# The attend matmuls of all eight heads issued in one run, in the step after the graph's scores

### Which function is being tuned?

```python
# layer 0, one head:
weight = adj * jnp.exp(einsum('bqd,bkd->bqk', query, keyt))
weight = weight / jnp.sum(weight, axis=2, keepdims=True)
x = _layernorm(x + einsum('bqk,bkd->bqd', weight, value))
# layer 1, eight heads:
scores = jnp.einsum('bhqd,bhkd->bhqk', q, k) * SCALE
scores = scores * (adj + adj)
attn = jax.nn.softmax(scores, axis=-1)
ctx = jnp.einsum('bhqk,bhkd->bhqd', attn, v)
x = _layernorm(x + (jnp.einsum('bse,fe->bsf', ctx, Wo) + bo))
```

### What does the change do?

The two calls `attend(t, 0)` and `attend(tail, 1)` become one, `attend(tail)`, which runs the 16 matmul calls of both groups for the graph before. It stands between the x1 transposes and transpose:2. VectorE's wait on oT_full counts one signal per graph instead of two. The matmuls, their operands and their order within a group are as before.

```diff
 TENSOR_ORDER:
 transpose:0
 scores:0 v1
 scores:1 transpose:1 g
-scores:2 x1T transpose:2 attend_last r
+scores:2 x1T attend transpose:2 r
 scores:3 q
 scores:4 transpose:3 s0
 scores:5 k transpose:4 v0 transpose:5
 scores:6 y p0T
-scores:7 transpose:6 transpose:7 xT attend_first a0
+scores:7 transpose:6 transpose:7 xT a0
...
-            def attend(g, group):
-                last = (group + 1) * PER_GROUP
-                pe.wait_ge(pT_by_act, g.count(n_act, act_pt_before[last]))
-                if last > act_pt_before[last]:
-                    pe.wait_ge(pT_by_dve, g.count(n_dve, last - act_pt_before[last]))
-                if group == 0:
-                    pe.wait_ge(v1_done, g.count())
-                    if (g + (-1)).started:
-                        pe.wait_ge(oT_done, (g + (-1)).count())
-                for k in range(C):
-                    for r in range(PER_GROUP):
-                        h = group * PER_GROUP + r
-                        mm = nc.tensor.matmul(oT_ps[HD * r:HD * r + HD, group, :], v1_sb[g.parity][:, k, h * HD:(h + 1) * HD],
-                                              pT_sb[h][:, k, :], start=(k == 0), stop=(k == C - 1), tile_position=(0, HD * r))
+            def attend(g):
+                pe.wait_ge(pT_by_act, g.count(n_act))
+                pe.wait_ge(pT_by_dve, g.count(n_dve))
+                pe.wait_ge(v1_done, g.count())
+                if (g + (-1)).started:
+                    pe.wait_ge(oT_done, (g + (-1)).count())
+                for group in range(GROUPS):
+                    for k in range(C):
+                        for r in range(PER_GROUP):
+                            h = group * PER_GROUP + r
+                            mm = nc.tensor.matmul(oT_ps[HD * r:HD * r + HD, group, :], v1_sb[g.parity][:, k, h * HD:(h + 1) * HD],
+                                                  pT_sb[h][:, k, :], start=(k == 0), stop=(k == C - 1), tile_position=(0, HD * r))
                 mm.then_inc(oT_full, 1)
...
-                          "attend_first": (t, lambda: attend(t, 0)), "attend_last": (tail, lambda: attend(tail, 1))}
+                          "attend": (tail, lambda: attend(tail))}
...
                     dve.wait_ge(r_done, tail.count())
-                    dve.wait_ge(oT_full, tail.count(GROUPS))
+                    dve.wait_ge(oT_full, tail.count())
```

### Where does the old version spend its time?

How to read it: one execution, slowest core, us unless ns; L and a number is a source line. 1 busy time by engine, 2 the same in 40 slices (tenths; PEclk the granted TensorE clock), 3 DMA queues, 4 the chain that set the end, 5 groups by cost and what they waited for, 6 DMA issues and landing times.

```text
span 753.6 us, 22516 instructions
## 1 busy us (share of the span) xinstructions
PE 703.3 (93%) x6192; PEld 635.2 (84%) x6192; DVE 645.7 (86%) x2289; ACT 563.9 (75%) x1677; POOL 318.5 (42%) x711
## 2 busy tenths in 40 slices
PE   6789999999999999999999999999999999999783
PEld 6778898888889988888898888889888888988661
DVE  1788989999998999999899999989999999999761
ACT  2457888777778887777878777788878778788672
POOL 1123533454454345545434454543445454344433
PEclk9999999999999999999999999999999999999997
DMA  5166555546665454666555456655545665554440
GB/s 167 43 155 155 130 136 142 138 130 162 167 156 127 129 138 130 155 167 163 129 126 138 130 149 167 167 127 132 138 130 141 167 167 131 133 139 100 122 117 29
DMA packets 79445, 103.06 MB, mean 137 GB/s; under 512 B 11840, under 2 KB 46656, under 8 KB 79424
## 3 DMA queue, kind: packets, MB, share of 16 engines
q1 hardware_dynamic: 78608, 102.28, 53.7%
q10 hardware_dynamic: 816, 0.53, 0.2%
HBM read 27.27 MB, written 8.39 MB: 47 GB/s over the span
## 4 chain that ended last, share of the span: by engine, by line
PE 42%; DVE 17%; ACT 13%; issue 13%; POOL 11%; DMA 1%; SPq 1%; POOLq 1%; DVEq 1%; ACTq 0%
PE work L491 20%; PE pT_ps L500 7%; ACT probs L725 5%; POOL rstd L411 5%; PE oT_ps L570 4%; DVE masked L853 4%; DVE x L974 4%; PE work L500 4%; PE score_ps L587 3%; POOL out L423 3%; PE work L646 3%; ACT pT L732 2%; ACT parts L769 1%; ACT p L779 1%; DVE p0T_lo L834 1%
## 5 line engine op out<-in xcount | busy, mean ns | idle before, releaser
L725 ACT ACTIVATE probs<-masked,neg_max 128x256 f32<-128x256 f32 x512 | 257.2, 509 | 81.8 <-POOL neg_max L431 61.6
L431 POOL TENSOR_SCALAR neg_max<-row_max 128x2 f32<-128x2 f32 x256 | 56.1, 219 | 369.5 <-DVE row_max L853 362.2
L853 DVE CUSTOM_DVE_ANT_0 masked<-score_ps,adj_heads 128x256 f32<-128x256 f32 x512 | 195.2, 419 | 10.1 <-PE score_ps L587 6.1
L500 PE MATMUL pT_ps<-ident,probs 128*128 128x128 f32 x1024 | 149.6, 273 | 1.8 <-ACT probs L725 1.0
L500 PEld LDWEIGHTS pT_ps<-ident,probs 128*128 128x128 f32 x1024 | 116.8, 140 | 4.9 <-issue 1.2
L587 PE MATMUL score_ps<-stacks 128*128 128x256 f32 x512 | 113.6, 304 | 2.8 <-DMA stacks<-parts 2.7
L732 ACT COPY pT<-pT_ps 128x512 f32<-128x512 f32 x192 | 114.2, 595 | 2.6 <-PE pT_ps L500 2.5
L725 ACT ACTIVATION_READ_ACCUMULATOR probs<-masked,neg_max 128x1 f32 x512 | 100.0, 195 | 0.0
L587 PEld LDWEIGHTS score_ps<-stacks 128*128 128x128 f32 x512 | 78.4, 191 | 3.7 <-DMA stacks<-parts 2.5
L500 PE MATMUL work<-ident,x 128*128 128x128 f32 x256 | 47.6, 289 | 27.4 <-DVE x L974 22.0
L570 PE MATMUL oT_ps<-pT,v 128*32 128x256 f32 x1024 | 69.2, 388 | 0.7 <-ACT pT L732 0.7
(11 more groups left out here) (130 smaller groups left out, 2215.1 us busy)
## 6 DMA issues: line engine op xcount, KB each, us to landing
stacks<-parts SPq DMA_DIRECT2D x512, 128.0 KB, 2.3
x<-in_x SPq DMA_DIRECT2D x32, 256.0 KB, 2.8
adj_front<-in_adj SPq DMA_DIRECT2D x32, 256.0 KB, 3.0
adj_heads<-in_adj SPq DMA_DIRECT2D x32, 256.0 KB, 3.4
out_x<-out SPq DMA_DIRECT2D x32, 256.0 KB, 2.3
wk_sb<-in_L_gnn_Wk_w ACTq DMA_DIRECT2D x1, 256.0 KB, 4.0
wq_sb<-in_L_gnn_Wq_w SPq DMA_DIRECT2D x1, 256.0 KB, 4.3
wv_sb<-in_L_gnn_Wv_w ACTq DMA_DIRECT2D x1, 256.0 KB, 5.1
```

The costliest lines, as they stand in the source:

```text
L431: nc.gpsimd.tensor_scalar(neg_max[:, h, :], row_max[:, h, :], -SCALE, 0.0, ALU.mult, ALU.add).then_inc(neg_max_done, 1)
L500: mm = nc.tensor.transpose(dst[:, a, c * P:(c + 1) * P], src[:, c, a * P:(a + 1) * P], ident[:])
L725: nc.scalar.activation(probs[h % RING][:, c, :], masked[h % RING][:, c, :], ACT.Exp, bias=neg_max[:, h, c:c + 1], scale=SCALE, accum_out=r ...
L853: nc.vector.tensor_tensor_reduce(masked[h % RING][:, c, :], score_ps[h % 2][:, c, :], adj_heads[g.parity][:, c, :], 1.0, LOWEST, ALU.mult, ...
```

### What were the times without the change?

| | before |
|---|---|
| time, median of 3 runs | 751.64 us (751.32 to 753.8) |
| span of the profiled execution | 753.6 us |
| mean granted TensorE clock | 0.989 of full |
| busy PE / DVE / ACT / POOL | 93% / 86% / 75% / 42% |
| attend matmuls (oT_ps, L570), all graphs | 69.2 us busy, 1024 records |
| their share of the chain that ended last | 4% |
| TensorE's idle time ahead of transposes of x and x1 | 27.4 us, of which 22.0 until DVE x L974 |

### What did the forecast say?

The prediction took a loop through three engines, not TensorE's sum of work, to bound the kernel near the change. +30 us less 3 us gave +27 us, from 751.6 to 779 us, range 762 to 787 us.

### What happened to the run time?

The kernel now needs 3.6% more time.

| | before | after |
|---|---|---|
| time, median | 751.87 us (751.32 to 753.8, 4 runs) | 779.16 us (775.81 to 785.93, 4 runs) |
| ratio to before | 1 | 1.0364 (95%: 1.0304 to 1.0425) |
| span of the profiled execution | 753.6 us | 778.8 us |
| TensorE busy / VectorE busy | 703.3 / 645.7 us | 712.6 / 644.2 us |
| mean granted TensorE clock | 0.989 | 0.987 |

The kernel became slower by 27.3 us with the same matmuls. From the page of the changed kernel: the span, the busy time of each engine (share of the span, instructions), the chain that ended last, and the attend group.

A forecast was written before the change was run, and what follows sets the result against it.

The forecast's parts named there:

- a loop through three engines: Near the change: TensorE's x1 transposes wait for VectorE's normalisation, which waits for GpSimd's rstd; 0.6 us in each step.
- Where it leaves, little on the path gets shorter: Ahead of a0: a0 up to 0.8 us earlier, VectorE's 0.48 us wait ahead of h0 gone, but the chain runs beside that.
- Where the group arrives, everything is on the chain: Between the x1 transposes and r: q, s0, k and y start 1.0 us later, VectorE and ScalarE work behind them.
- The two terms, +30 and -3 us: 1.0 us in some 30 steps where the group arrives; 3 us off for earlier a0 and h0 statistics helping rstd.
- TensorE comes earlier to the x1 transposes and waits longer there: At the x1 transposes: time TensorE saves where the group leaves becomes waiting; no size given.
- The way to an end that is not slower: h0's statistics, 0.48 us earlier, hold rstd; about 0.5 us slack behind q; about 751 us; chance within 0.3% 0.07.

### Why was the prediction right?

The main cause, shown: the change puts a second attend group between the x1 transposes and q, on a stretch of TensorE alone that stands on the loop which sets the length of a step. With that group's matmuls left out of the changed kernel it takes 752.13 us, the time of the kernel before; with the last group issued twice in the kernel before, behind the x1 transposes, that kernel takes 779.95 us against 779.16 us of the change.

- **Bound "by a loop through three engines and not by TensorE's sum of work": right, with one engine more.** The chain passes ScalarE too, in the changed kernel for 17% of the span. TensorE was busy for 93% of the span, and yet leaving 8 matmuls a graph out of the kernel before changed nothing (753.4 us, ratio 1.0019, 0.999 to 1.0048). The Trainium skill, Perfetto Trace Analysis, section Identifying the Most-Contended Engine, says to judge TensorE by its FLOP rate and the busy share of its weight loads, and to optimize the engine with the highest share first. By the busy shares, 86% for VectorE and 84% for the weight loads, that would be VectorE by a little; no run here gave VectorE less work, so this is not tested. The Trainium skill, Perfetto Trace Analysis, section Optimization Strategy, says to find the gaps on the engine and what ends them. The trace agrees that this leads to the loop: TensorE's matmuls waited 15.4 us in 540 us for VectorE's x1, and x1 waited for GpSimd's rstd (6.4 us).
- **"Where it leaves, little on the path gets shorter": right, and it was less than allowed for.** The prediction took 3 us off for an earlier a0, the attend of layer 0, whose result VectorE adds up to h0 and whose statistics rstd and so x1 need. Without the first group at the end of the step a step is 21.83 us against 21.89 us, 0.06 us shorter, about 2 us in the kernel and within the noise of the timed runs. In the changed kernel VectorE's wait ahead of h0 is gone, as said, but x1 then waits longer for rstd (15.7 against 6.4 us in 540 us), which GpSimd starts behind the output of the graph before. No row shows the 0.8 us by which a0 was said to come earlier; in the steps that were read h0 started 4.22 us ahead of x1 (354.27 and 358.49 us) against 3.68 us before (349.40 and 353.08 us), so 0.54 us earlier.
- **Where the group arrives, everything is on the chain and starts "1.0 us later": the place right, the size a little too large.** In one run of 32 records the attend takes 1.86 us on the chain, against 1.00 us for 16: the second group costs 0.86 us. 0.86 less 0.06 is the 0.80 us by which a step grew (21.89 to 22.69 us). The two terms, +30 and -3 us, were off by about 3 and 1 us in opposite directions; in some 31 steps the measured ones give +25 us, where the timed runs show +27.3 us; the other 2 us are not accounted for. That the forecast of 779 us meets the measured 779.16 us to 0.2 us is therefore luck; the mechanism and the size to within some 3 us are not.
- **"TensorE comes earlier to the x1 transposes and waits longer there": right in kind, wrong in where most of it went.** The weight loads' wait for x1 grew from 24.0 to 31.9 us in 540 us; 21.4 us of their waiting came up earlier in the order, at the head transposes that need ScalarE's exponentials.
- **The way to an end that is not slower**, slack behind q and rstd held by h0's statistics, did not come. Behind q there was none: VectorE already waited there 19.3 us in 540 us, and then 35.1 us. The statistics of h0 are a second branch of nearly the same length: with the first group doubled in its old place, at the end of the step, the kernel takes 777.59 us, and GpSimd waits 0.76 us a step for them. So rstd did not hang on GpSimd's output alone, as the prediction had it: in the step of the kernel before that was read, the output ended at 351.69 us, the statistics at 351.92 and GpSimd's neg_max at 351.96 us, and rstd followed all three.

Other causes of the 27 us are ruled out. Neither the single call, nor its wait on all eight pT at once, nor the late release of what it reads is the cause: the changed kernel without the first group's matmuls keeps all three and takes 752.13 us. Nor is it that the first group comes a step later: with both groups in the next step, the first ahead of the x1 transposes, the kernel takes 754.44 us. Nor is it the order of transpose:2 and the last group: with the last group issued twice and transpose:2 still ahead of it the increase is all there (779.95 us), and putting the last group ahead of transpose:2 alone gave 757.61 us (ratio 1.0054, 1.0009 to 1.0098). About 2 of these few microseconds show in the trace: in every second step the attend waits up to 0.4 us for ScalarE's copy of head 7, and a step is 21.97 us in place of 21.89. The rest stays open, and they do not simply add up, since 752.13 us were measured with the same order.

### What carries over to other kernels?

In a pipeline of engines with fixed orders, price a moved piece by its two places, not by its sum: find the loop that closes once per step, follow it through the engine that does the moved work, and count what stands on it between the point where the engine waits and the point that the others wait for. A place where taking work out brings nothing can still have no room for more: here two branches of the loop ended within 0.1 us of each other (351.92 and 351.96 us in the step that was read), so a second group in either place cost 25.5 and 27.9 us (777.59 and 779.95 us against 752.07), while taking the first group out of its place at the end of the step brought nothing (753.4 us). Taking the last group out from behind the x1 transposes was not measured. If such a run of matmuls must be late, put it ahead of the wait, where the engine idles anyway (754.44 us), and not behind it (779.16 us).

### What did the runs show of the hardware?

The attend's matmuls write 32 partitions each at four tile positions and overlap: 16 records of 379 ns took 1.07 us together, and 32 in one run 1.86 us on the chain, so a group that follows its like costs 0.86 us and not 1.00. The Trainium skill, TensorE: Matmul & The Clock Gate, Part 3 (Packing small matmuls), states that matmuls at different tile positions run concurrently. The trace agrees, though not by the lengths of the records, since untiled records overlap as well: q's 12 untiled records of 0.28 us, of the same 256 columns but of type fp32r, take 1.44 us, 0.12 us each, and the attend's come at 0.05 to 0.07 us each.
